# The last stage of a four-layer graph network: indices read in place, eight row buffers and eight product banks

### Which function is being tuned?

```python
h = jnp.maximum(_layernorm(x, axis=-1), 0.0)
x = x + _L3_gnn_ref(h, adj, L3_gnn_W1, L3_gnn_b1, L3_gnn_W2, L3_gnn_b2, 1, 4)
...
def _L3_gnn_ref(x, A, W1, b1, W2, b2, sigma, k):
    z = _lap_mul(A, x) @ W1 + b1
    z = jax.nn.leaky_relu(z, negative_slope=0.1)
    sq = jnp.sum(z * z, axis=-1)
    d2 = jnp.maximum(sq[:, None] + sq[None, :] - 2.0 * (z @ z.T), 0.0)
    S = jnp.exp(-jnp.sqrt(d2 + 1e-10) / (2.0 * sigma))
    ranks = jnp.argsort(jnp.argsort(-S, axis=-1), axis=-1)
    S = jnp.where(ranks < k, S, 0.0)
    A2 = S + A
    return _lap_mul(A2, x) @ W2 + b2
```

### Which lines change?

GpSimd's loop over groups becomes a program of 128 gathers written out one after the other. Each reads its column of indices in `TI` directly, without the copy. `near` names eight buffers inside the tile `gath`, each with a semaphore of its own, and a tile's gathers wait for the use of the buffer eight tiles before. TensorE's products go to eight banks in turn; the second group's products are written out, and the loop holds two groups. VectorE takes the product and the rows from the bank and buffer of that order.

```diff
+NEAR = 2 * G
...
+        near = [gath[:, i // G, (i % G) * TOP:(i % G + 1) * TOP, :] for i in range(NEAR)]
...
-        s_gath2 = [sem(f"nearest_gathered{i}") for i in range(2)]
+        s_gath2 = [sem(f"nearest_gathered{i}") for i in range(NEAR)]
...
-            def blocks(u, q, j0, j1):
+            def blocks(u, q, j0, j1, to=None):
                 w = WIDTH[u]
+                to = bank[q] if to is None else to
...
-                    i = pe.matmul(bank[q][:, 0:3 * w], panel[:, q, j, :], of_block if w < FE else parts_of[u][:, j, :],
+                    i = pe.matmul(to[:, 0:3 * w], panel[:, q, j, :], of_block if w < FE else parts_of[u][:, j, :],
...
-            with pe.Fori(1, NG) as g:
-                for q in range(G):
-                    product(5, g, q, 3)
+            def last_product(g, r, q):
+                T = (g + 2 * NG) * G + q
+                pe.wait_ge(s_load[q], 16 * (g + 3 * NG + 1))
+                pe.wait_ge(s_sum, T - 3)
+                pe.sem_inc(waited["pe"], 1)
+                blocks(5, q, 0, NT, bank[r * G + q]).then_inc(s_lprod, 1)
+            for q in range(G):
+                last_product(1, 1, q)
+            with pe.Fori(1, NG // 2) as h:
+                for r in range(2):
+                    for q in range(G):
+                        last_product(2 * h + r, r, q)
...
-            def last_gathers(g, q):
-                t = NT + g * G + q
-                pool.wait_ge(s_gath_used, t + 1)
-                pool.tensor_copy(idx_now[:, q % 2, 0:TOP], TI[:, ds(g * G + q, 1), :].rearrange("p a k -> p (a k)")
-                                 ).then_inc(s_idx, 1)
-                pool.wait_ge(s_idx, t + 1)
-                pool.sem_inc(waited["pool"], 1)
+            for t in range(NT):
+                if t >= NEAR:
+                    pool.wait_ge(s_gath_used, NT + t - NEAR + 3)
                 for k in range(TOP):
-                    pool.indirect_dma_start(gath[:, q % 2, k, :], None, g2_dram,
-                                            bass.IndirectOffsetOnAxis(idx_now[:, q % 2, k:k + 1], axis=0)
-                                            ).then_inc(s_gath2[q % 2], 16)
-            with pool.Fori(0, NG) as g:
-                for q in range(G):
-                    last_gathers(g, q)
+                    pool.indirect_dma_start(near[t % NEAR][:, k, :], None, g2_dram,
+                                            bass.IndirectOffsetOnAxis(TI[:, t, k:k + 1], axis=0)
+                                            ).then_inc(s_gath2[t % NEAR], 16)
...
-            def last(g, r, peeled):
+            def last(h, r, peeled):
+                g = 2 * h + r
...
-                    take_product(5, (g + 2 * NG) * G + q, q)
+                    take_product(5, (g + 2 * NG) * G + q, q, r * G + q)
...
-                    dve.wait_ge(s_gath2[q % 2], 16 * TOP * (g * 2 + q // 2 + 1))
+                    dve.wait_ge(s_gath2[r * G + q], 16 * TOP * (h + 1))
...
-                        dve.scalar_tensor_tensor(agg[:, q, 0:F], gath[:, q % 2, k, :], sg[:, q, k:k + 1],
+                        dve.scalar_tensor_tensor(agg[:, q, 0:F], near[r * G + q][:, k, :], sg[:, q, k:k + 1],
```

More of the change, by code:

```diff
@@ L1454, in _, with take_product @@
             operand(0, NG - 1)
-            def take_product(u, T, q):
+            def take_product(u, T, q, b=None):
+                b = q if b is None else b
                 dve.wait_ge(s_lprod, T + 1)
                 w = WIDTH[u]
-                dve.tensor_reduce(agg[:, q, 0:w], bank[q][:, 0:3 * w].rearrange("p (k f) -> p f k", k=3),
+                dve.tensor_reduce(agg[:, q, 0:w], bank[b][:, 0:3 * w].rearrange("p (k f) -> p f k", k=3),
                                   axis=AX, op=ALU.add).then_inc(s_sum, 1)
@@ L2105, in last @@
                     t = g * G + q
-                    take_product(5, (g + 2 * NG) * G + q, q)
+                    take_product(5, (g + 2 * NG) * G + q, q, r * G + q)
                     dve.wait_ge(s_sum, (g + 2 * NG) * G + q + 5)
-                    dve.wait_ge(s_gath2[q % 2], 16 * TOP * (g * 2 + q // 2 + 1))
+                    dve.wait_ge(s_gath2[r * G + q], 16 * TOP * (h + 1))
                     for k in range(TOP - 1):
-                        dve.scalar_tensor_tensor(agg[:, q, 0:F], gath[:, q % 2, k, :], sg[:, q, k:k + 1],
+                        dve.scalar_tensor_tensor(agg[:, q, 0:F], near[r * G + q][:, k, :], sg[:, q, k:k + 1],
                                                  agg[:, q, 0:F], ALU.mult, ALU.add).then_inc(s_last, 1)
                         dve.wait_ge(s_last, c.up())
-                    dve.scalar_tensor_tensor(agg[:, q, 0:F], gath[:, q % 2, TOP - 1, :], sg[:, q, TOP - 1:TOP],
+                    dve.scalar_tensor_tensor(agg[:, q, 0:F], near[r * G + q][:, TOP - 1, :], sg[:, q, TOP - 1:TOP],
                                              agg[:, q, 0:F], ALU.mult, ALU.add).then_inc(s_gath_used, 1)
@@ L2126, in _ @@
             last(0, 0, True)
-            last(1, 1, True)
+            last(0, 1, True)
             with dve.Fori(1, NG // 2) as h:
-                last(h * 2, 0, False)
-                last(h * 2 + 1, 1, False)
+                last(h, 0, False)
+                last(h, 1, False)
 _INS = ['x', 'adj', 'L0_gnn_weight', 'L0_gnn_bias', 'L1_gnn_weight', 'L2_gnn_W', 'L3_gnn_W1', 'L3_gnn_b1',
```

### What does the profiler show before the change?

The page is one execution under the profiler, slowest core; times in us unless marked ns, Lnnn a source line. Parts: engine busy times, 40 slices in busy tenths (PEclk is TensorE's granted clock), DMA queues, the critical chain, the costliest instruction groups (busy, mean ns, idle before and its releaser), DMA issues.

```text
span 1761.0 us, 37056 instructions
## 1 busy us (share of the span) xinstructions
PE 1561.2 (89%) x11433; PEld 1025.3 (58%) x11433; DVE 1275.5 (72%) x3508; ACT 700.8 (40%) x1113; POOL 577.5 (33%) x816
## 2 busy tenths in 40 slices
PE   3599999968888888999979999699999999889984
PEld 3467767647777677566646666478544434345542
DVE  5399999988999999555657666242599999944443
ACT  2334444425555555033332223466465555610000
POOL 2423223337777777011110001233000000047765
PEclk9899999989999999999989999799999999999997
DMA  4467777743433333222213223144100000034441
GB/s 156 173 253 265 286 273 287 288 144 90 121 110 103 114 100 115 82 96 94 90 34 126 87 86 114 58 131 125 36 1 6 6 12 6 6 104 142 151 140 48
DMA packets 97578, 205.11 MB, mean 116 GB/s; under 512 B 10912, under 2 KB 61728, under 8 KB 89328
## 3 DMA queue, kind: packets, MB, share of 16 engines
q1 hardware_dynamic: 73008, 172.58, 28.6%
q0 software_dynamic: 11840, 25.52, 5.3%
q10 hardware_dynamic: 12672, 6.29, 1.2%
HBM read 178.13 MB, written 26.21 MB: 116 GB/s over the span
## 4 chain that ended last, share of the span: by engine, by line
PE 47%; DVE 21%; issue 16%; POOL 9%; DMA 3%; ACT 2%; DVEq 1%; POOLq 1%; SPq 1%; ACTq 0%
PE bank L687 17%; PE bank L556 7%; PE bank L755 6%; DVE partsA L2063 6%; POOL gath L1385 5%; PE bank L641 4%; PE bank L822 4%; PE bank L561 2%; PE bank L541 2%; DVE gath L1659 2%; DVE cand L1526 2%; PE bank L521 2%; DMA gath<-last_features,idx_now 1%; PE bank L511 1%; PE bank L823 1%
## 5 line engine op out<-in xcount | busy, mean ns | idle before, releaser
L687 PE MATMUL bank<-partsB,panel 128*128 128x387 bf16 (+1 forms) x2048 | 354.8, 334 | 29.2 <-DVE agg L1460 13.7
L687 PEld LDWEIGHTS bank<-partsB,panel 128*128 128x128 fp8e4 x2048 | 202.4, 99 | 177.2 <-issue 28.6
L822 PE MATMUL bank<-wide,partsA 128*128 128x512 f32 x512 | 263.2, 596 | 6.3 <-ACT rows L1104 4.9
L641 PE MATMUL bank<-partsB,first 128*128 128x128 bf16 x3072 | 221.8, 221 | 39.6 <-DVE gath L1659 20.9
L1526 DVE MAX8 cand<-bank 128x8 f32<-128x128 f32 x1024 | 216.9, 278 | 41.1 <-POOL found L1213 21.2
L641 PEld LDWEIGHTS bank<-partsB,first 128*128 128x128 fp8e4 x3072 | 194.2, 98 | 84.3 <-issue 66.0
L556 PE MATMUL bank<-partsA,panel 128*128 128x387 bf16 x1024 | 217.7, 335 | 23.0 <-DVE cand L1526 14.2
L889 ACT ACTIVATE panel<-bank 128x1024 fp8e4<-128x1024 bf16 x128 | 130.7, 1023 | 174.8 <-PE bank L541 174.8
L1302 POOL DMA_INDIRECT gath<-pool_features,idx_now x160 | 162.8, 1018 | 55.3 <-issue 46.1
L1104 ACT COPY rows<-bank 128x512 f32<-128x512 f32 x256 | 133.3, 615 | 116.3 <-DVE partsA L2079 87.6
L1659 DVE TENSOR_REDUCE gath<-bank 128x128 f32<-128x512 f32 x256 | 172.5, 680 | 7.4 <-PE bank L641 7.1
(11 more groups left out here) (274 smaller groups left out, 2168.7 us busy)
## 6 DMA issues: line engine op xcount, KB each, us to landing
rows<-in_adj SPq DMA_DIRECT2D x64, 1024.0 KB, 7.5
panel<-adjT_panels SPq DMA_DIRECT2D x128, 512.0 KB, 3.3
adjT_panels<-panel SPq DMA_DIRECT2D x32, 512.0 KB, 3.0
panel<-adjT_panels SPq DMA_DIRECT2D x64, 256.0 KB, 2.9
gath<-pool_features,idx_now POOLq DMA_INDIRECT x160
overflow_maxima<-wide POOLq DMA_DIRECT2D x1, 2048.0 KB, 18.1
pool_features<-gsc ACTq DMA_DIRECT2D x8, 256.0 KB, 2.3
rows<-overflow_maxima SPq DMA_DIRECT2D x8, 256.0 KB
```

The costliest lines, as they stand in the source:

```text
L641: i = pe.matmul(first_bank(n, peeled)[:, b * P:(b + 1) * P], first[:, q % 2, j, :], pparts[:, j, k * FE:k * FE + F], start=(k == 0), stop= ...
L687: i = pe.matmul(bank[q][:, 0:3 * w], panel[:, q, j, :], of_block if w < FE else parts_of[u][:, j, :], start=(j == 0), stop=(j == NT - 1))
L822: pe.matmul(o[:, :], zs[:, q % 2, :], zT[:, c * 512:(c + 1) * 512], start=True, stop=False)
```

### How long did it take before?

| | before |
|---|---|
| measured time, median of 3 | 1764.77 us (1760.38 to 1766.83) |
| profiled execution, its own time | 1762.94 us |
| span of its trace | 1761.0 us |
| TensorE matmuls (PE), share of the span | 89% |
| VectorE (DVE) | 72% |
| ScalarE (ACT) | 40% |
| GpSimd (POOL) | 33% |
| granted TensorE clock, mean | 0.967 of full speed |

### What was expected?

GpSimd's string of gathers in the last stage was taken as the bound. Some 22 us from seams, 22 to 26 us by totals; taking 25 us from 1764.8 gave 1740 us, expected range 1731 to 1752 us.

### Faster or slower?

The kernel now needs 1.5% less time.

The changed kernel takes 1735.69 us (median of 8 runs, 1733.56 to 1738.0), the kernel before 1763.42 us on the same chips (1759.67 to 1766.83): a ratio of 0.9845, 95% interval 0.9832 to 0.9859, and 27.7 us less.

What follows compares the result with a forecast made beforehand.

Steps and rivals of the forecast that it cites:

- the string of gathers sets the end: Last stage: GpSimd's gathers bound the kernel, VectorE waits for rows at every tile, only about 9 us follow the final gather.
- The forecast's total of 163 us: Last stage on GpSimd: 128 gathers at mean 0.973 us with 0.30 us between them need 163 us, against 189 us before.
- The copy and its semaphore round trip, 0.70 us a seam: Between tiles on GpSimd: removing copy and round trip cuts the gap from 1.00 to 0.30 us, 31 seams, some 22 us.
- The loop turns: GpSimd's gather loop: the change also removes its turns, named beside waits for a buffer, with no size of its own.
- TensorE would not take over: End of last stage: TensorE's last product moves from near 1735 to near 1722 us, ahead of the last gather near 1727.
- eight banks should take most of its waiting away: TensorE's products in the last stage: eight banks remove most of its 13.7 us of waiting for VectorE to empty a bank.
- the long written-out program waits for its own instructions: Unrolled gathers or TensorE's doubled loop: 0.3 us more at 128 gathers, 38 us, about 1777 us; slower by over 0.5%: 0.04.
- an earlier first gather: Start of the last stage on GpSimd: the first gather starts nearly 1 us sooner because no copy stands ahead of it.

### Why the prediction came out right, and where its mechanism did not

**The main cause.** In the loop of the kernel before, the wait for the copy of a tile's indices is carried by a semaphore increment that GpSimd's sequencer (the part that reads its instructions and hands them on) executes by itself, and the next gather starts only 0.76 us after that increment. The change drops it together with the copy. With copy and increment put back into the changed kernel, still written out and with all eight buffers and banks, it takes 1760.53 us against 1762.21 for the kernel before, a ratio of 0.9986; with the copy and its wait but not the increment, 1744.25 against 1761.57, 0.9903; with neither, 1735.69 against 1763.42, 0.9845. The traces show the same steps in the string from the first to the last gather: 188.3 us before; 187.0 with copy and increment, written out; 170.1 with the copy alone; 162.4 with neither. So 16.9 of the 25.9 us are the increment that held the wait (0.54 us at each of 31 seams makes 16.7). The copy with its wait is 0.16 us a seam, 5.0 us. The other 2.7 us of the copy's step are single longer gaps, one of 1.66 us inside a tile, whose cause no run shows. The rest of the change is 1.3 us, as much as the one wait for a row buffer in the kernel before.

**That the string of gathers sets the end: right.** The span fell by 28.9 us, 25.9 of it between the first and the last gather (188.3 to 162.4 us); the tail behind the last gather is 9.4 us in both. The forecast's total of 163 us for 128 gathers with 0.30 us between them met 162.4.

**"The copy and its semaphore round trip, 0.70 us a seam": the right sum under the wrong name.** The gap between tiles did fall from 1.00 to 0.30 us. But a copy with its round trip, written out, makes it 0.46 us, 0.16 more than without: 31 seams of that are 5 us of the 22 forecast. The other 0.54 us a seam came from the lone increment, which the prediction didn't price though it stands in the diff as `pool.sem_inc(waited["pool"], 1)`. The sum held all the same because the 0.70 us were read off the whole gap and the change drops both parts of it; a change that dropped the loop and kept copy and increment would have gained next to nothing (1760.53 us). The prediction's row names 0.81 us of idle time released by the copy, which is what ended last; that the sequencer stood at another instruction when the copy ended, the row doesn't show. The chain of waits of the kernel before does (start us, us, what; POOLq is GpSimd's sequencer, L1383 the increment):

```profile
1608.80 0.95 POOL gath L1385
1609.74 0.21 POOL idx_now L1380
1609.95 0.02 issue
1609.98 0.02 POOLq L1383
1609.99 0.76 issue
1610.75 0.96 POOL gath L1385
```

The loop turns, which the prediction also named, show no cost: with the loop and eight buffers the string took 186.8 us, written out 187.0.

**Why the increment costs that much only there.** With the increment but no copy the kernel took 1737.02 us against 1761.95, and the gaps stayed at 0.30 us: its wait, for a buffer used eight tiles earlier, was long met, and the last increment ran 15.6 us before its gather. Where the increment carried the wait for the copy, the sequencer reached the next gather only after the copy had ended, and the gather started 0.76 us after that. Where the same wait was on the gather itself, the gather started 0.27 us after the copy. So neither an increment nor a wait costs this by itself. What costs it is a wait not yet met on an instruction that the sequencer executes alone: it stops the sequencer from running ahead. The Trainium skill draws this difference: in "Perfetto Trace Analysis", section "Sequencer-only Instruction (DRAIN, etc)", the wait is in the sequencer, which is ready for the next instruction only afterwards; in section "DMA Instruction — SWDGE (GPSIMD)" the wait is in a queue behind a sequencer that is already free. The runs agree: 0.76 us with the wait on the one, 0.27 us on the other.

What fills the 0.76 us has no record of its own, but the run with increments and no copies gives an estimate. At the start of its stage, where nothing holds the sequencer, one increment follows the next after 2.01 us, with four gathers between them on the sequencer:

```profile
1563.58 0.02 POOLq L1393
1563.59 0.80 issue
1564.40 0.99 POOL gath L1395
1565.39 0.21 issue
1565.59 0.02 POOLq L1393
```

That is about 0.50 us for the sequencer to take up one gather (the next three spacings, of 1.97 us, say 0.49). With the 0.27 us that a gather needs anyway when its own wait is met, this makes 0.77 us, against 0.76 measured. The fit is close, but no run tests it.

**TensorE would not take over: right, its end too late by 10 us.** It was forecast to end near 1722 us and ended at 1712.5, 23.1 us earlier than before. The forecast counted only the 13.7 us of waiting. The same 912 matmuls of the stage also took 151.3 us of busy time where they had taken 160.1: before, the clock granted in the 20 us stretches from 1560 to 1720 us averaged 0.83 to 0.91 of full speed in four of them, part of the time at the lower of its two levels (1.2 and 2.4 GHz), each with a wait of TensorE in it or just ahead. In the kernel after it was full in every such stretch from 1560 to 1700. The step "eight banks should take most of its waiting away" named the wrong part. With the gather program changed alone, two row buffers and four banks, its wait for VectorE fell from 13.7 to 1.1 us and the kernel took 1738.69 us against 1761.57. With eight buffers and eight banks but the loop and the copy, it took 1762.13 against 1761.57, ratio 1.0004 (0.9994 to 1.0014), though TensorE then waited for VectorE not at all. That wait was not a limit, and with gathers that come in time it goes away without more banks.

**The rival, that the long written-out program waits for its own instructions: it did not happen.** It was priced at 38 us, 0.3 us for each gather, and about 1777 us (1740 and 38 make 1778). All 127 later gathers in the changed kernel's trace wait 0.30 us or a hundredth more, none longer, and TensorE's last 896 matmuls ran without a break.

**The size.** Forecast 25 us, measured 27.7. The forecast took an amount inside its 22 to 26 us and left out the nearly 1 us that it named for an earlier first gather; the profile has 25.9 us in the string and 0.6 at its head (the first gather comes 0.91 us after the operation ahead of it, where it came 1.53 us after).

### What carries over to other kernels?

Look at what carries a wait. A wait that is usually unmet should ride on the instruction that needs it; on a lone semaphore operation of the sequencer it stops the sequencer from running ahead, and here cost 0.54 us at each of 31 seams. A small copy or more buffers are poor suspects until a run has priced them: here the copy was 0.16 us a seam when its wait came right behind it and 0.07 us when it was made a tile ahead, and the deeper rings alone changed nothing. An engine that is seen waiting for a bank may only be waiting for what delays the bank's reader.

### What of the hardware was not expected

```profile
1573.19 0.95 POOL gath L1395
1574.14 0.03 issue
1574.17 0.02 POOLq L1393
```

In two kinds of place the sequencer had been held, and the next gather came late by about the same time: 0.76 us after the increment that waited for a copy, and 0.80 us at the start of the stage, where the sequencer had waited for what precedes the gathers (its last record, an increment, at 1563.58 us, next gather at 1564.40, in the run with increments but no copies). In that run and in the changed kernel, where it was not held afterwards, 0.30 us lay between two gathers, with an increment between them on the sequencer or without.
